# SyncE issues the read of query and key weights without waiting for the small reads

## The edit

The wait of SyncE for the twelve small reads is taken out. The reads themselves, their queue and VectorE's wait for them stay.

```diff
@@ -537,7 +537,6 @@
                         for dst, src in first:
                             sp.dma_start(dst, src).then_inc(first_in, 16)
 
-                        sp.wait_ge(small_in, 16 * len(small))
                         sp.dma_start(w_qkv[:, :, :], dram["w_qkv"]).then_inc(qkv_in, 16)
                         sp.dma_start(att[:, :, :, :].rearrange("q g m i -> q (g m i)"), dram["att_sums"]).then_inc(qkv_in, 16)
                         for dst, src in rest:
```

## The computation

```python
h = tok(x, ...)                                   # patches, norm, product, norm, positions
h = h + attn0(layernorm(h), w_qkv, reattn_w, ...) # 16 heads of 64, re-mixed and normed over heads
h = h + ffn0(layernorm(h), W_in, b_in, W_out)     # 8 decision trees of 255 nodes
h = h + attn1(layernorm(h), w_in, b_in, ...)      # 16 heads of 16
h = h + ffn1(layernorm(h), gate_w, ..., sw2, sb2) # 2 of 16 experts, and a shared one
```

## The kernel as it stood

| | before |
|---|---|
| time, median of 3 | 1573.44 us (1572.22 to 1578.53) |
| profiled execution | 1573.57 us, span 1571.6 us |
| TensorE products | 1460.1 us busy (93%) |
| VectorE, ScalarE, GpSimd | 749.6, 589.7, 439.7 us busy |
| mean granted clock of TensorE | 0.976 |
| wait of SyncE at L541 | 11.9 us, once |

### One profiled run, no edit

One profiled execution on the slowest core, in us unless ns is written; L12 is line 12 of the kernel. 1 busy time (PEld: TensorE's weight loads), 2 busy tenths in 40 slices (PEclk: granted clock), 3 DMA queues, 4 the chain that ended last, 5 costly groups with the idle time before them and its releaser, 6 DMA issues. The chain is left out here.

```text
span 1571.6 us, 28915 instructions
## 1 busy us (share of the span) xinstructions
PE 1460.1 (93%) x11191; PEld 1043.3 (66%) x11191; DVE 749.6 (48%) x2025; ACT 589.7 (38%) x1269; POOL 439.7 (28%) x316
## 2 busy tenths in 40 slices
PE   5688899999999999999999999999888789999996
PEld 3556667767776776677677767766666656666664
DVE  5053464575557367655745573674544431121121
ACT  1231533462455235334623542463333223333332
POOL 1061241042214023320422141233100124454453
PEclk9799999999999999999999999999999989999999
DMA  7300000000000000000000000000008122333332
GB/s 261 134 4 20 1 24 1 9 9 24 2 9 9 23 9 9 24 2 9 9 23 2 9 20 12 9 9 1 2 8 334 73 85 41 54 52 51 54 52 33
DMA packets 30480, 59.58 MB, mean 38 GB/s; under 512 B 12903, under 2 KB 24311, under 8 KB 26972
## 3 DMA queue, kind: packets, MB, share of 16 engines
q1 hardware_dynamic: 17222, 44.01, 8.5%
q0 software_dynamic: 11328, 13.42, 5.4%
q10 hardware_dynamic: 1798, 0.32, 0.1%
HBM read 46.22 MB, written 12.11 MB: 37 GB/s over the span
## 5 line engine op out<-in xcount | busy, mean ns | idle before, releaser
L624 ACT ACTIVATE we<-bank 128x288 f32<-128x288 f32 (+3 forms) x400 | 182.3, 498 | 265.7 <-PE bank L865 104.0
L786 PE MATMUL bank<-xTB,we 128*128 128x288 f32 x704 | 204.1, 426 | 16.0 <-DVE big L1285 12.2
L598 POOL TENSOR_TENSOR var<-var,const 100x36 f32<-100x36 f32 x32 | 199.9, 6246 | 58.7 <-DVE we L1238 58.1
L786 PEld LDWEIGHTS bank<-xTB,we 128*128 128x128 f32 x704 | 129.3, 196 | 64.2 <-DVE big L1285 14.6
L1563 PE MATMUL bank<-we,big 128*128 x408 | 150.3, 491 | 0.0
L865 PE MATMUL bank<-we 128*128 128x288 f32 x512 | 136.4, 419 | 13.4 <-DMA we<-in_att_sums 12.6
L786 PE MATMUL bank<-big,we 128*128 128x288 f32 x512 | 125.5, 406 | 0.0
L865 PEld LDWEIGHTS bank<-we 128*128 128x128 f32 x512 | 97.2, 195 | 39.3 <-issue 12.8
L879 PE MATMUL bank<-we 128*101 128x512 f32 x256 | 120.0, 597 | 0.3 <-ACT we L624 0.2
L1525 POOL DMA_INDIRECT out<-w_out,slot x51 | 80.9, 1586 | 125.8 <-ACT w_out L1641 116.1
L786 PEld LDWEIGHTS bank<-big,we 128*128 128x128 f32 x512 | 96.7, 190 | 28.4 <-issue 2.3
(11 more groups left out here) (171 smaller groups left out, 2268.9 us busy)
## 6 DMA issues: line engine op xcount, KB each, us to landing
we<-in_we SPq DMA_DIRECT2D x1, 11968.0 KB, 32.9
we<-in_patches SPq DMA_DIRECT2D x8, 864.0 KB, 5.7
we<-in_we SPq DMA_DIRECT2D x1, 3264.0 KB, 10.9
we<-in_w_qkv SPq DMA_DIRECT2D x1, 3072.0 KB
token_x<-xg SPq DMA_DIRECT2D x8, 288.0 KB, 2.6
out<-big SPq DMA_DIRECT2D x8, 288.0 KB, 2.6
we<-in_we SPq DMA_DIRECT2D x1, 2176.0 KB, 10.9
we<-in_w_tree SPq DMA_DIRECT2D x1, 2048.0 KB, 26.6
```

Of the source, the lines that this page charges most:

```text
L598: nc.gpsimd.tensor_tensor(var[:, 2, :], var[:, 1, :], minus[0:SP2, 0:L], ALU.pow).then_inc(mix_rstd.sem, 1)
L624: nc.scalar.activation(dst, src, ACT.Identity, **kw).then_inc(sem.sem, 1)
L786: last = nc.tensor.matmul(dst, weight[0:n, k, cols], x[0:n, k, :], start=k == 0, stop=k == chunks - 1)
```

## On the chip

New time over old: 1.0151, so slower.

| | before | changed |
|---|---|---|
| time, median of 4 runs each | 1572.83 us | 1599.07 us (1592.63 to 1600.64) |
| ratio to before, 95% interval | | 1.0151 (1.0114 to 1.0187): 1.5% slower |
| profiled execution | 1573.57 us, span 1571.6 us | 1598.91 us, span 1597.0 us |
| TensorE products busy | 1460.1 us | 1455.8 us |
| mean granted clock of TensorE | 0.976 | 0.978 |

The account below looks back on a forecast made before the run. The prediction took the kernel's start to be bound by reads from memory, not by TensorE. Reads landing 3.5 us earlier gave 1573.4 - 3.5 = 1569.9 us; it predicted 1570.0 us, range 1566.0 to 1574.0 us.

Parts of the forecast that it names:

- What bounds the start: TensorE's first query and key product, at 50.69 us, waits for the reads of w_qkv and att_sums; 12.61 us without work.
- How much earlier those reads land: w_qkv is issued about 12 us earlier, but w_qkv and att_sums land only 3.5 us earlier, near 47.2 us.
- The competition: Small reads left at 10 us share engines with w_qkv; a few microseconds' delay costs nothing, with 8 us to spare.
- The case named for the other side: Small reads alternating with large packets land only at 38 us; copies end at 51.7 us, the kernel at about 1574.5 us.

## Afterwards

### Why the prediction was wrong

It said 1570.0 us, by a sum of -3.5 us, and gave 0.04 to a kernel slower by over 0.5%; the kernel took 1599.07 us against 1572.83. The main cause: without the wait, the large reads in SyncE's queue (att_sums and the nine weights behind it) are in flight together with the twelve small reads in ScalarE's queue, a transfer engine takes one packet of each queue in turn, and VectorE gets the small reads at 66.6 us instead of 19.2.

**What bounds the start: right.** The prediction said that the first query and key product waits for w_qkv and att_sums, not for the work on the first patches. In the kernel before it did, by 12.6 us. When the small reads were put ahead of w_qkv in one queue, with no wait, the product still waited 12.1 us for att_sums and started at 49.83 us.

**How much earlier those reads land: about right, and worth nothing.** It forecast 3.5 us. In the trace the last of the 101 packets of att_sums starts 4.3 us earlier, at 45.0 instead of 49.4 us. By then the product was waiting for something else.

**The competition: this step failed, and it is the cause of the result.** The prediction said that the small reads would be delayed by a few microseconds, that the work from VectorE's statistics to ScalarE's copies had 8 us to spare, and that the delay costs nothing. They landed at 66.6 instead of 14.2 us, and the products started 14.4 us after that, at 80.94. The two queues share 16 transfer engines, and an engine takes one packet of each in turn. Between two packets of 64 bytes then passes the time of the large one: 0.3 us next to att_sums, 0.6 us next to the 16-KB packets of later weights. And one engine has by far the most of them: att_sums (in SyncE's queue) and g_head (one of the small reads, 6 KB) have 101 partitions, and both lie on one engine with all their packets; between 26 and 44 us it served 59 of each. The number that shows the cause: with the read of g_head cut into 96 and 5 rows, and nothing else changed, ScalarE was free at 16.9 instead of 40.7 us, the small reads landed at 39.9 us, and the kernel took 1573.05 us, 0.34% above before instead of 1.5%. With the wait put back between w_qkv and att_sums the kernel was as before (ratio 1.0005), so w_qkv's early issue alone is harmless. With the wait between att_sums and the further weights it was 0.56% slower. With the small reads ahead of w_qkv in SyncE's own queue, and no wait, it was as fast as before (ratio 0.9982, interval 0.9963 to 1.0002). So what the removed wait did was not to hold back w_qkv but to hold back att_sums and the nine weights behind it until the other queue was empty.

**A path that the prediction left out: ScalarE as issuer.** It priced only the wait for the data. But ScalarE issues the small reads itself, and where its queue doesn't drain, its next issue doesn't end: two reads took 25.36 us to issue, and its first copy started at 42.0 us instead of 16.7. This moved the end of the turned embedding (the transposes ahead of VectorE's statistics) from 27.7 to 54.4 us, 26.7 us. VectorE's statistics could then have started there, but the late data held them for another 69.2 - 54.4 = 14.8 us. Together 41.5 us, of which the old wait for att_sums hid about 11; 30.25 us were left. The two are not two separate losses: in the changed kernel the late data end last, and would have set the path without the hold of ScalarE too. What the hold costs by itself is seen in the run without the wait and with the read of att_sums cut into 96 and 5 rows, where the data come early enough: the product started at 64.15 us, 13.5 us later than before; taking 14.8 us off the changed kernel's 80.94 gives 66.1. The sign was to be had before: the same two issues already took 5.53 us in the kernel before, while patches, constants and w_tok filled the engines from 2 to 10 us.

**The case named for the other side: right in kind, too small.** It had the small reads at 38 us and the kernel at 1574.5 us. It set an end to the alternation without counting packets on the busiest engine. Its way from the small reads to the products was nearly right: 2.6 and 11.1 us in the sum, 14.4 us in the changed kernel. The run with g_head cut in two is close to that case, with 39.9 us, products at 54.22 us and 1573.05 us.

What stays open is how much of ScalarE's hold is due to each single small read. What limits the number of reads that a queue takes before its issuer is held was not tried either.

### What to carry to other kernels

A wait between two queues of reads may be a guard for the small ones and not a loss: before taking it out, count the packets, not the bytes, that each queue has on the busiest transfer engine, and take it that a small one will be served once per large one. Put small reads that are needed soon ahead of the large ones in the same queue, or keep the large ones back; and keep many small issues off an engine that computes: ScalarE did nothing else until its last small read was issued, at 40.7 us. Look at the partition counts as well: the read of 101 partitions went through one engine and took 27 us, and cut into 96 and 5 rows it took 2 us.

### What was not expected of the hardware

- Turns one for one between two queues on one transfer engine, regardless of size: 59 packets of 64 bytes and 59 of 4608 bytes in 18 us.
- The packets of att_sums on their one engine start 0.18 us apart when no weights follow, and 0.27 us apart when the other engines are full with them ((45.0 - 17.8) / 101).
- An engine can be held for 25 us by the issue of two reads of 1 KB each, because of what stands ahead of them in its queue: with g_head, the read just ahead, cut into 96 and 5 rows, the issue of the same two took 0.83 us, and the longest hold was 7.39 us, at the next two reads.
- SyncE, too, is held: its issue of w_tree took 13.79 us in the kernel before and 17.82 us in the changed one. With att_sums cut in two w_tree's issue took 0.43 us, and the next hold came after three more reads, 9.37 us for w_sh1, w_sh3 and w_sh2.
